# Attention with q and k of a head from seven block products (Strassen) instead of eight, exponentials kept in PSUM, and a new order on all engines

**Trace summary.** The page is one execution under the profiler, slowest core; times in us unless marked ns, Lnnn a source line. Parts: engine busy times, 40 slices in busy tenths (PEclk is TensorE's granted clock), DMA queues, the critical chain, the costliest instruction groups (busy, mean ns, idle before and its releaser), DMA issues.

```text
span 1210.1 us, 20758 instructions
## 1 busy us (share of the span) xinstructions
PE 1185.7 (98%) x6400; PEld 1036.5 (86%) x6400; DVE 860.4 (71%) x1490; ACT 819.8 (68%) x1527; POOL 316.1 (26%) x281
## 2 busy tenths in 40 slices
PE   5999999999999999999999999999999999999798
PEld 4888889898888989888898988889898888988677
DVE  6676776767677676767777676777767677777883
ACT  2677767776776767677676767767676776767753
POOL 4232223314222331422223141222314122230310
PEclk9999999999999999999999999999999999999899
DMA  4444534553453455355344535444453544444401
GB/s 121 90 106 102 110 80 88 106 108 85 101 112 80 85 108 109 82 104 108 84 84 105 111 80 107 105 89 82 102 111 82 108 102 89 82 102 96 103 1 70
DMA packets 354549, 114.34 MB, mean 94 GB/s; under 512 B 305888, under 2 KB 348384, under 8 KB 354528
## 3 DMA queue, kind: packets, MB, share of 16 engines
q1 hardware_dynamic: 354528, 114.08, 44.4%
HBM read 36.44 MB, written 2.10 MB: 32 GB/s over the span
## 4 chain that ended last, share of the span: by engine, by line
PE 96%; DVE 2%; DMA 1%; ACT 1%; issue 0%; POOL 0%; SPq 0%; DVEq 0%; POOLq 0%; ACTq 0%
PE psC L782 61%; PE psC L834 17%; PE psS L782 17%; PE psS L795 1%; DMA res<-in_L_attn_hidden_states 0%; DVE p L710 0%; DMA pt<-p 0%; DVE stats L610 0%; DVE res L669 0%; DVE probs L634 0%; POOL wos L403 0%; ACT probs L516 0%; DVE xT L640 0%; DVE qkT L735 0%; DVE attn L655 0%
## 5 line engine op out<-in xcount | busy, mean ns | idle before, releaser
L782 PE MATMUL psC<-xT,wqk 128*128 128x512 f32 x1536 | 370.6, 390 | 1.5 <-DVE xT L640 1.5
L782 PEld LDWEIGHTS psC<-xT,wqk 128*128 128x128 f32 x1536 | 285.0, 188 | 60.2 <-DVE xT L640 1.9
L534 ACT ACTIVATE pT<-pt 128x1024 fp32r<-128x1024 f16 (+3 forms) x384 | 305.5, 841 | 2.4 <-DMA pt<-p 2.4
L782 PE MATMUL psS<-qkT 128*128 128x512 f32 (+2 forms) x1152 | 245.5, 342 | 1.1 <-ACT probs L516 1.1
L710 DVE SCALAR_TENSOR_TENSOR p<-probs,p 128x128 f16<-128x128 f32 (+7 forms) x256 | 222.2, 873 | 16.2 <-ACT p L525 16.2
L704 DVE TENSOR_TENSOR psS<-psS,mask 128x128 f32<-128x128 f32 x256 | 75.8, 296 | 220.3 <-PE psS L782 219.7
L669 DVE SCALAR_TENSOR_TENSOR res<-psC,rinv,res 128x512 f32<-128x512 f32 x256 | 186.6, 744 | 60.6 <-PE psC L782 54.0
L834 PE MATMUL psC<-pT,v 128*128 128x512 f32 (+2 forms) x1152 | 221.5, 346 | 1.1 <-DVE res L669 1.1
L834 PEld LDWEIGHTS psC<-pT,v 128*128 128x128 f32 x1152 | 196.8, 188 | 29.8 <-DVE res L669 2.1
L782 PEld LDWEIGHTS psS<-qkT 128*128 128x128 f32 x1152 | 198.4, 189 | 27.8 <-ACT probs L516 1.6
L516 ACT ACTIVATE probs<-psS,negmax 128x128 f32<-128x128 f32 (+7 forms) x256 | 188.9, 738 | 45.2 <-DVE negmax L706 43.5
(11 more groups left out here) (55 smaller groups left out, 607.6 us busy)
## 6 DMA issues: line engine op xcount, KB each, us to landing
raw<-in_L_attn_wkv SPq DMA_DIRECT2D x64, 256.0 KB, 4.0
raw<-in_L_attn_wq SPq DMA_DIRECT2D x32, 256.0 KB, 3.0
raw<-in_L_attn_wo SPq DMA_DIRECT2D x32, 256.0 KB, 4.4
pt<-p SPq DMA_TRANSPOSE x256, 3.3
res<-in_L_attn_hidden_states SPq DMA_DIRECT2D x8, 256.0 KB, 5.2
out<-res SPq DMA_DIRECT2D x8, 256.0 KB, 2.0
raw<-in_L_ffn_k SPq DMA_DIRECT2D x3, 256.0 KB, 3.3
scl<-in_L_ffn_s SPq DMA_DIRECT2D x3, 0.5 KB, 4.9
```

The costliest lines, as they stand in the source:

```text
L534: last = nc.scalar.activation(pT[:, :, places, :], src[:, :, first_kt:first_kt + m, :], ACT.Copy, scale=1.0 / UP)
L782: last = nc.tensor.matmul(out_ap, w, x, start=(k == 0), stop=(k == len(terms) - 1))
```

**Old kernel.**

- time, median of 3 runs: 1211.36 us (1211.25 to 1211.84)
- the profiled execution's own time, and its span: 1211.91 us, 1210.1 us
- busy: TensorE, VectorE, ScalarE, GpSimd: 1185.7, 860.4, 819.8, 316.1 us
- shares of the span: 98%, 71%, 68%, 26%
- the chain that ended last: TensorE 96%, VectorE 2%

**Reference program.**

```python
x = x + attn(layernorm(x))          # x: (1, 1024, 512), float32
x = x + ffn(layernorm(x))
# attn, H = 32 heads, 128 wide:
q = (x @ wq).reshape(B, S, H, 192)[..., :128]
k, v = the two parts of x @ wkv, each (B, S, H, 128)
scores = einsum('bqhd,bkhd->bhqk', q, k) * 192 ** -0.5      # causal
out = einsum('bhqk,bkhd->bqhd', softmax(scores), v).reshape(B, S, H * 128) @ wo
# ffn: three 512 x 512 layers with weights of +1 and -1, relu between them
```

**Patch.** With the tokens in two halves and the 512 features in two halves, q and k of a head are a 2x2 block product, and it is computed by seven products of sums (Strassen in Winograd's form): 7 chains of 6 matmuls instead of 4 of 12. The token sums are made once at the start (`block_sum`, `part`), the weight sums for each head on GpSimd (`sums`). VectorE adds the products up in `qk32` (`gather`), ScalarE makes the high part from it, GpSimd the remainder. The values read the same token blocks, which takes another sum of their weights (`split_values`). The exponential overwrites the scores in PSUM, the scale moves from q into it, and a score buffer comes free after the fp16 remainder instead of after the exponential. Mask and maximum are one instruction. `attn` holds 512 tokens instead of 1024, the transposed tiles have two places instead of four, and all lists of steps are new.

```diff
-            def project_qk(g, j, n, bank):
-                side, c = n // 2, n % 2
...
-                terms = []
-                for d in range(DC):
-                    terms += halves(lambda w: wqk[:, side, w, d, :], lambda w: xT[:, w, d, c * CH:(c + 1) * CH])
-                chain(psC[:, bank, :], terms).then_inc(done["qk"], 1)
+PRODUCT = {1: (A11, B11), 2: (A12, B21), 3: (S2, T2), 4: (S3, T3), 5: (S1, T1), 6: (S4, B22), 7: (A22, T4)}
+            def product(g, j, n, bank):
+                a, b = PRODUCT[n]
...
+                terms = []
+                for d in range(2):
+                    terms += halves(lambda w: wqk[:, w, a, d, :], lambda w: xb[:, b, w, d, :])
+                chain(psC[:, bank, :], terms).then_inc(done["x"], 1)
 # scores
-                wait(pe, exp_done, count(g, j, 8, n - 1))
+                wait(pe, p_lo, g, 8, j, n - 1)
 # VectorE
-            def qk_lo(g, j, n, bank, nth=None):
...
-                nc.vector.scalar_tensor_tensor(lo, psC[:, bank, :], SCALE if side == 0 else 1.0, hi.bitcast(F32),
-                                               ALU.mult, ALU.subtract).then_inc(lo_done["qk"], 1)
+            def gather(g, j, n, bank):
...
+                product = psC[:, bank, :]
+                if n == 5:
+                    to, base32 = qk32[:, 1:4:2, :], qk32[:, 1:3, :]
+                    product = psC[:, bank:bank + 1, :].to_broadcast([P, 2, CH])
...
+                nc.vector.tensor_tensor(to, product, base32, ALU.add).then_inc(gathered[n], 1)
-                        nc.vector.tensor_tensor(diag, diag, mask[:, :], ALU.add).then_inc(masked, 1)
-                        dve.wait_ge(masked, count(g, j, 8, n + 1))
-                        nc.vector.tensor_reduce(negmax[:, n:n + 1], psS[:, n % 2, off:off + width], AX_X, ALU.max,
-                                                negate=True).then_inc(max_done, 1)
+                nc.vector.tensor_tensor_reduce(row, row, mask[:, S - width:S], -SCALE, 3e38, ALU.add, ALU.min,
+                                               negmax[:, n:n + 1]).then_inc(max_done, 1)
 # ScalarE
-                nc.scalar.activation(qkT[:, side, j % 2, HI, c * CH:(c + 1) * CH], psC[:, bank, :], ACT.Copy,
-                                     scale=SCALE if side == 0 else 1.0).then_inc(hi_done["qk"], 1)
+                nc.scalar.activation(x1[:, :], psC[:, bank, :], ACT.Copy).then_inc(x1_kept, 1)
+                nc.scalar.activation(qkT[:, qk_slot(j, n), HI, :], qk32[:, AT[n], :], ACT.Copy) \
+                    .then_inc(qk_hi_done[n], 1)
-                wait(act, p_lo, count(g, j, 8, n - 1))
-                nc.scalar.activation(probs[:, n % 2, 0:width], psS[:, n % 2, off:off + width], ACT.Exp,
+                nc.scalar.activation(row, row, ACT.Exp,
+                                     bias=negmax[:, n:n + 1], scale=-1.0, accum_out=rowsum[:, j % 2, n:n + 1]) \
-                for first_kt, m, places in sections(n):
-                    last = nc.scalar.activation(pT[:, :, places, :], src[:, :, first_kt:first_kt + m, :],
-                                                ACT.Copy, scale=1.0 / UP)
+                nc.scalar.activation(pT[:, :, places_of(n), :], src, ACT.Copy, scale=1.0 / UP).then_inc(placed, 1)
 # GpSimd (a split is a copy to fp32r and a subtraction)
+            def qk_lo(g, j, n):
+                wait(pool, qk_hi_done[n], g, 1, j, 1)
...
+                nc.gpsimd.tensor_tensor(lo, qk32[:, AT[n], :], hi.bitcast(F32), ALU.subtract) \
+                    .then_inc(qk_lo_done[n], 1)
+            def sums(g, j):
+                q1, q2 = raw[:, 0, 0:2 * DN], raw[:, 0, 2 * DN:4 * DN]
+                k1, k2 = raw[:, 1, 0:2 * DN], raw[:, 1, 2 * DN:4 * DN]
...
+                nc.gpsimd.tensor_tensor(q1, k1, q1, ALU.subtract).then_inc(sum_done, 1)
+                nc.gpsimd.tensor_tensor(k1, k1, k2, ALU.add).then_inc(sum_done, 1)
+                split(raw[:, 1, 2 * DN:4 * DN], slots(HI, A22, 1), slots(LO, A22, 1), sum_hi, sum_lo,
...
+                nc.gpsimd.tensor_tensor(k2, q1, k2, ALU.add).then_inc(sum_done, 1)
+                nc.gpsimd.tensor_tensor(q2, q2, k2, ALU.subtract).then_inc(sum_done, 1)
+                split(raw[:, 1, :], slots(HI, S1, 2), slots(LO, S1, 2), sum_hi, sum_lo,
...
+                split(raw[:, 0, :], slots(HI, S3, 2), slots(LO, S3, 2), sum_hi, sum_lo,
...
+            def split_values(g, j, n):        # three times for a pair of heads, before: two splits
...
+                if n == 2:
+                    nc.gpsimd.tensor_tensor(src, src, part(HI, 0).bitcast(F32), ALU.add).then_inc(wv_sum, 1)
+                    nc.gpsimd.tensor_tensor(src, src, part(LO, 0).bitcast(F32), ALU.add).then_inc(wv_sum, 1)
 # SyncE, before a transpose
+                            wait(sp, placed, g, 8, j, n - 1)
 # VectorE, once at the start: four sums and five remainders of 128x1024
+                nc.vector.tensor_tensor(to, a, b, ALU.subtract).then_inc(t32_done, 1)
+                nc.vector.tensor_tensor(xb[:, block, LO, :, :], src, xb[:, block, HI, :, :].bitcast(F32),
+                                        ALU.subtract).then_inc(t_lo, 1)
 # the order of TensorE for a pair of heads (x1 to x7 are the products)
+    pv1@-1 s3@0 v0@0 s4@0 v1@0 s5@0 x3@1 v2@0 x4@1 v3@0 s6@0 x5@1 o4@-1 s7@0 x6@1 o5@-1 x7@1 o6@-1 pv0@0 v4@0 o7@-1
+    s0@1 v5@0 s1@1 v6@0 o0@0 v7@0 o1@0 s2@1 o2@0 s3@1 o3@0 pv1@0 s4@1 x1@2 s5@1 x2@2 o4@0 x3@2 s6@1 x4@2 s7@1 x5@2
+    x6@2 o5@0 x7@2 o6@0 pv0@1 o7@0 x1@3 s0@2 x2@3 o0@1 o1@1 s1@2 o2@1 s2@2 o3@1
```

More of the change, by code:

```diff
@@ L71 @@
[L71 to L78, removed]
+B11, B21, T3, B22, T1, T2, T4 = range(7)
+A11, A12, S3, S4, S1, S2, A22 = range(7)
@@ L95, in parse @@
     return out
[L98 to L112, removed]
@@ L115, in chain_banks @@
[L115 to L137, removed]
@@ L140, in tail_banks @@
[L140 to L162, removed]
@@ L165, in block_at, with exists, group_steps @@
-def block_at(kt, i):
[L168 to L178, removed]
+def exists(g, step):
+    return 0 <= GH * g + step[1] < HEADS
+def group_steps(orders, g):
+    steady = parse(orders[0])
+    if g is None:
+        return steady
+    before = parse(orders[1]) if orders[1] else [x for x in steady if exists(-1, x)]
+    if g == -1:
+        return before
+    done = [(s, j - GH, n) for s, j, n in before] if g == 0 else []
+    if g == NG - 1 and orders[2]:
+        return parse(orders[2])
+    if g == NG:
+        if orders[2]:
+            gone = [(s, j - GH, n) for s, j, n in parse(orders[2])]
+            every = [(s, j, n) for s, j, n in steady if j < 0]
+            return [x for x in every if x not in gone]
+        return [x for x in steady if exists(g, x)]
+    return [x for x in steady if exists(g, x) and x not in done]
@@ new lines, in steady_banks, with plan_banks @@
+def steady_banks():
+    uses = [x for x in parse(TENSOR_ORDERS[0]) if x[0] in CHAINS]
+    assert len(uses) == len(BANKS)
+    return {(step, j % GH, n): int(b) for (step, j, n), b in zip(uses, BANKS)}
+def plan_banks():
+    steady = steady_banks()
+    held, used, now, plan = [None] * NB, [0] * NB, 0, {}
+    for g in range(-1, NG + 1):
+        for step, j, n in group_steps(TENSOR_ORDERS, g):
+            if step not in CHAINS:
+                continue
+            now += 1
+            b = steady[step, j % GH, n] if 0 <= g < NG - 1 else min(range(NB), key=lambda b: used[b])
+            before = held[b] and (held[b][0], held[b][1] - GH * g, held[b][2])
+            held[b], used[b] = (step, GH * g + j, n), now
+            plan[g, step, j, n] = (b, before)
+    for step, j, n in group_steps(TENSOR_ORDERS, None):
+        if step in CHAINS:
+            for g in range(2, NG - 1):
+                assert plan[g, step, j, n] == plan[1, step, j, n], (g, step, j, n)
+    ffn = {}
+    for k, use in enumerate(FFN_CHAINS):
+        now += 1
+        b = min(range(NB), key=lambda b: used[b])
+        before = held[b] if held[b][0] == "ffn" else (held[b][0], held[b][1] - GH * NG, held[b][2])
+        ffn[use] = (b, before)
+        held[b], used[b] = ("ffn", k, 0), now
+    return plan, ffn
@@ new lines, with bank_of, bank_at @@
+PLAN, FFN_PLAN = plan_banks()
+def bank_of(g, step, j, n):
+    if (g, step, j, n) in PLAN and isinstance(g, int):
+        return PLAN[g, step, j, n][0]
+    return PLAN[1, step, j, n][0]
+def bank_at(g, step, j, n):
+    for d in (0, -1, 1):
+        if isinstance(g, int):
+            key = (g + d, step, j - GH * d, n)
+        else:
+            key = (1, step, j - GH * d, n)
+        if key in PLAN:
+            return PLAN[key][0]
+    raise AssertionError((step, j, n))
+def block_at(kt, i):
+    return 1 + 4 * kt + i - 4 if i >= 4 else 33 - 5 * kt + i
@@ L258, in build @@
         scl_in = sem("scl_in")
[L259 to L263, removed]
+        kern_in = [sem(f"kern_in{n}") for n in range(3)]
+        loaded = {k: sem(f"loaded_{k}") for k in ("q", "k", "o", "v0", "v1")}
```

(290 more changed lines are left out.)

563 lines of the change are left out of this document (299 added, 264 removed).

**Forecast.** The prediction took TensorE to bound the kernel: 1211.4 us, less 43.7 for removed matmuls, plus 6 at the start and 4 for waits in the heads, gives 1177.7 us, range 1167 to 1197.

**Effect.** Run time went down by 1.1%.

| | before | after |
|---|---|---|
| time, median | 1211.49 us (1211.25 to 1211.84) | 1199.12 us (1197.06 to 1199.39) |
| ratio, 95% interval | | 0.9893 (0.9881 to 0.9906) |
| the profiled execution's own time, and its span | 1211.91, 1210.1 us | 1197.06, 1195.3 us |
| TensorE busy, and the rest of the span | 1185.7, 24.4 us | 1149.0, 46.3 us |

The kernel became faster by 12.4 us, about 1%, where 1211.4 - 1177.7 = 33.7 us were forecast; the time lies above the range. The profiled execution is the fastest of the four of the kernel after, so its span is 14.8 us shorter.

A forecast was written before the change was run, and what follows sets the result against it.

The forecast's parts named there:

- TensorE sets the time, and 43.7 us go: Heads: TensorE, always busy, loses six of 48 matmuls per head at 0.2275 us, 43.7 us over 32 heads.
- No other engine becomes the limit: Heads: by summed work VectorE stays near 27 us of 36 per head, GpSimd at most 26 of 36.
- The held score buffer as the way to come out slower: Heads: buffers held through fp16 copy and remainder; 0.25 us waits at 256 score tiles, 64 us, about 1232 us; slower 0.07.
- The 4 us put down for waits in the heads: Heads: an estimated 4 us added for waits that the tighter order leaves.
- The start, "+6 us": Before the first full products: nine wide VectorE operations, some 12 us, about half hidden by value projections, adding 6 us.
- "same": Whole kernel: the outcome of no real change in time, given chance 0.02, beside faster 0.91 and slower 0.07.

**Why the prediction was right in its heads and wrong in its size.**

**The main cause.** The change gains 43.4 us in the heads and gives most of it back before they run full: in the first 90 us TensorE is idle 33.4 us in place of 13.3 us, and its matmuls there take about 5 us longer at the lower clock. With two lists of the start reordered (GpSimd's weights of the second head earlier, ScalarE's square root first) and the token sums left out, the kernel took 1180.5 us in place of 1199.1 us, with the work of the heads as it was. The reordering alone, which leaves nothing out, took it to 1191.5 us; the token sums belong to the change, so what the kernel gained without them is their price and not a gain that can be had.

**TensorE sets the time, and 43.7 us go: right.** Counting six 512-column matmuls fewer per head at 0.2275 us, the prediction had 43.7 us; a pair of heads takes 67.73 us in place of 70.44, which is 43.4 us for 16 pairs. TensorE is busy 120.00 of 120 us from 300 us on, both before and after.

**No other engine becomes the limit: right.** VectorE's busy time from 300 to 420 us went from 84.62 to 86.39 us. GpSimd's over the whole run went from 316.1 to 755.4 us, 23.6 us per head against the forecast of at most 26, and TensorE waited for nothing between 90 and 1110 us.

**The held score buffer as the way to come out slower: it did not come.** The prediction feared 0.25 us of waiting at each of 256 score tiles, as a buffer is now held until the fp16 remainder is made. TensorE waited for that remainder 5.6 us in all, in seven waits at the two ends, 4.2 us of them in the first 90 us, where before it had waited 0.5 us for the exponentials. Between 90 and 1110 us there is no such wait. The 4 us put down for waits in the heads were not there either; that this term was too large hid 4 us of what the start missed, which is luck.

**The start, "+6 us": the step that failed.** The prediction counted VectorE's nine wide operations for the token sums, 12 us, and let the value projections on TensorE hide half of them. The cost was nearly right: the nine took 13.4 us. The overlap was wrong, and everything else at the start stood at nothing: in place of 6 us it cost about 25 us, 20.1 of idle time and 5 of slower matmuls, because a start is a chain through engines and not a sum on one of them:

- The value projections were over at 30.1 us, when VectorE had done one of its nine operations and was at the second, and the first product of token sums began at 35.46 us. A token block goes through a transpose, a copy by ScalarE, a sum by VectorE, another copy and a subtraction. With the token sums left out, and the token blocks split straight from PSUM, the kernel took 1189.1 us, 10.0 us less.
- GpSimd works its list in order. The second head's weights stood behind the first head's remainders, which had to wait for VectorE and ScalarE; TensorE waited 6.30 us. With that one entry moved forward the kernel took 1194.7 us, 4.4 us less, as another 2.64 us of waiting came in its place. The prediction had looked at GpSimd's sum alone.
- ScalarE did two weight copies and a table load of 1.28 us before the square root of the layer norm, so the first transposes began 2.7 us later than before. With the root first as well the kernel took 1191.5 us, another 3.2 us less.
- The first head's score tiles waited 3.7 us more than before for their buffers. No run takes that away; with the other three edits together 3.0 us of such waits were left.
- After the waits of 5.34 and 6.30 us the granted clock was 0.5: 24 matmuls took 8.05 us where 5.6 would do at 0.2275 us each, six took 2.90 us where 1.55 would do; short chains right behind them make it about 5 us in all. No term of the prediction stood for that.

The account of the profiled execution: 43.4 us gained, less 20.1 us of idle time in the first 90 us, less about 5 us at the lower clock, less 1.6 us of waits at the end (9.4 against 7.8 us), leaves 16.7 us; the span fell by 14.8 us. The last 2 us are not assigned. With all three edits, the token sums left out among them, the kernel is at 1180.5 us, still some 12 us above the 1168.2 us that 1211.6 - 43.4 would be; what of that could be had was not tried.

**The chances.** A change of less than 2% either way, which is what "same" stands for, had been given 0.02, while the stated range ran up to 1197 us, 1.2% below the kernel before. The two do not fit together; the outcome, about 1%, lies inside the one and outside the other.

**What to carry to other kernels.**

Price a change to a pipelined kernel twice: once by the period of its steady stretch, and once by the chain from the first load to the first full period, engine by engine and in list order, because new preparation there is paid at full length when nothing overlaps it. For an engine that works a list in order, ask for each entry what stands ahead of it and what that waits for, even when the engine is idle by its sum. Count the matmuls behind a wait too: here those behind waits of 5.34 and 6.30 us on TensorE ran at half the clock and took 2.4 and 1.4 us longer.

**What the runs showed of the hardware.**

VectorE and GpSimd held each other up at the start. The timeline of VectorE in the changed kernel shows equal operations of two lengths:

```profile
11.04 0.16 DVE L743 TENSOR_TENSOR nrm<-nrm 128x4 f32<-128x4 f32 x1
...
20.36 1.21 DVE L743 TENSOR_TENSOR nrm<-nrm 128x4 f32<-128x4 f32 x1
...
27.92 1.97 DVE L772 TENSOR_TENSOR xn<-pt 128x1024 f32<-128x1024 f32 x1
30.00 1.88 DVE L772 TENSOR_TENSOR xn<-p,xn 128x1024 f32<-128x1024 f32 x1
...
41.04 1.21 DVE L772 TENSOR_TENSOR p<-p,xn 128x1024 f32<-128x1024 f32 x1
```

and so does that of GpSimd:

```profile
28.77 2.02 POOL L442 TENSOR_TENSOR wqk<-raw,one 128x512 fp32r<-128x512 f32 x1
```

The sums at 27.92 and 30.00 us ran beside GpSimd's splits and took 1.97 and 1.88 us; the one at 41.04 us ran while GpSimd was idle and took 1.21 us. GpSimd's copy at 28.77 us, beside these sums, took 2.02 us, the equal one at 50.20 us took 1.04 us. An operation on four elements per partition, 0.16 us at 11.04 us, took 1.21 us at 20.36 us and ended with GpSimd's split of 20.28 to 21.55 us. The Trainium skill ("SBUF — State Buffer", Who interferes with whom) says that VectorE with two SBUF inputs contends with a GpSimd operation that reads SBUF, over ports that are an exclusive lock. The trace agrees: the small operation was held for as long as GpSimd's split ran. In the heads, where GpSimd was busy 68% of the time (693.00 of 1020 us), VectorE's additions of a product in PSUM and an operand in SBUF (`qk<-psC,x`) took 684 ns on average, as much as the 683 ns of the remainders from PSUM before, beside a GpSimd that was busy 26%. What this cost the kernel by itself no run shows.

The fused mask and maximum took 765 ns on average, with a read of the accumulator of 141 ns that begins before it ends, where the mask addition and the reduction had taken 296 and 758 ns.
